# Value banks at attention's seam, weight loads in tiles 6 and 7, and dense experts interleaved by pairs

### What does this kernel compute?

```python
# layer 0: attention with 16 query heads of 128 in 4 groups; 8 token tiles of 128
scores = jnp.einsum('bgqtd,bgksd->bgqts', q, k) / math.sqrt(D)
scores = jnp.where(causal, scores, -jnp.inf)
probs = jax.nn.softmax(scores, axis=-1)
out = jnp.einsum('bgqts,bgksd->btgqd', probs, v).reshape(b, t, G * QPG * D)
return out @ wo
...
# layer 0: feed-forward; all 8 dense basis experts for every token, mixed by a router
probs = jax.nn.softmax(xt @ w_router, axis=-1)
topk_p, topk_idx = jax.lax.top_k(probs, TOPK)
gate = (xt @ w_gate).reshape(T, K, I)
up = (xt @ w_up).reshape(T, K, I)
basis = jax.nn.silu(gate) * up
...
shared = jax.nn.silu(xt @ shared_w_gate) * (xt @ shared_w_up) @ shared_w_down
out = out + shared
...
x = x + ga * _L0_attn_ref(h, ...)
h = _layernorm(x, axis=-1) * (1 + cb) + sb
x = x + gb * _L0_ffn_ref(h, ...)
```

### What was edited?

Four things are moved; no arithmetic is changed.

- The PSUM banks of the value groups around the seam: group 13 goes to bank 3 of the score tensor instead of bank 1, group 15 to bank 1 of the transposes' tensor instead of the shared output bank. The waits follow: score 64 waits for group 11 instead of 13, score 65 for group 13 instead of the residual of tile 2, group 13 for that residual, and groups 13 and 15 for no earlier group. The low half of the groups' output is taken in the same step for group 13 alone, and one step later for the others of tile 3.
- The layout of the weights in the query region: the staging area lies where the queries of tile 4 were, so the gate weights can be loaded from unit 80 on and the up weights at unit 105; their halves are made at steps 98, 102, 115 and 118 instead of 115, 116, 121 and 122, those of the shared weights at 122 instead of 124, of the down weights at 129 instead of 126.
- The experts are cut into single pairs (t, j): three pairs in two steps, instead of five pairs every third step, on all engines.
- GpSimd makes the low half of the down weights ahead of the first tile's basis sum.

```diff
-        wgu_f = slot(6, 7).rearrange("p (k n) -> p k n", k=KE)
+        wgu_f = slot(4, 5).rearrange("p (k n) -> p k n", k=KE)
...
-        wgu = slot(4, 6).bitcast(BF16).rearrange("p (w m k n) -> p w m k n", w=2, m=2, k=KE)
-        wsh = slot(6, 7)[:, 0:1024].bitcast(BF16).rearrange("p (w k n) -> p w k n", w=2, k=KE)
-        wdn = slot(6, 7)[:, 1024:1792].bitcast(BF16).rearrange("p (w k n) -> p w k n", w=2, k=3)
+        wgu = slot(5, 7).bitcast(BF16).rearrange("p (m w k n) -> p w m k n", w=2, m=2, k=KE)
+        wsh = slot(4, 5)[:, 0:1024].bitcast(BF16).rearrange("p (w k n) -> p w k n", w=2, k=KE)
+        wdn = slot(7, 8)[:, 0:768].bitcast(BF16).rearrange("p (w k n) -> p w k n", w=2, k=3)
...
         def pv_bank(G):
 
             if G % 2 and G <= GT - 3:
-                return psS[:, 1, :]
-            return psT[:, 1, :] if G > GT and G % 2 else psO[:, :]
+                return psS[:, 3 if G == GT - 3 else 1, :]
+            return psT[:, 1, :] if G % 2 else psO[:, :]
...
         def pv_before(G):
 
-            if G % 2:
-                return G - 2 if G <= GT - 3 or G > GT + 1 else G - 1 if G < GT else -1
-            return G - 1 if G == GT else G - 2
+            return G - 2 if G not in (GT - 3, GT - 1) else -1
...
+        EXPERT_ORDER = [(t, j) for t in range(NT + 3) for j in range(5)]
+
         def expert_steps(st_):
 
-            return [(st_ - NU - 6) // 3] if NU + 6 <= st_ < NU + 20 and (st_ - NU - 6) % 3 == 0 else []
+            k = st_ - NU - 6
+            return EXPERT_ORDER[-(-3 * k // 2):-(-3 * (k + 1) // 2)] if k >= 0 else []
 
         NSTEP = NU + 23
-        EXPERTS_LEFT = range(len([1 for n_ in range(NSTEP) if expert_steps(n_)]), NT + 3)
+        EXPERTS_LEFT = EXPERT_ORDER[sum(len(expert_steps(n_)) for n_ in range(NSTEP)):]
...
-        WSPLIT = [(NT - 1) * HQ + n_ for n_ in (3, 4, 9, 10, 12, 14)]
+        WSPLIT = [(NT - 2) * HQ + n_ for n_ in (2, 6, 19, 22, 26)] + [NU + 1]
...
-                if u == 7 * HQ - 2:
-                    sp.wait_ge(scores, 7 * HQ)
+                if u == 5 * HQ:
+                    sp.wait_ge(scores, 5 * HQ)
                     sp.dma_start(wgu_f, d["wg"].rearrange("(k p) n -> p k n", p=P)).then_inc(loaded["wgu"], 16)
-                if u == WSPLIT[1] - 1:
+                if u == WSPLIT[1] + 3:
                     sp.wait_ge(w_lo, 2)
                     sp.dma_start(wgu_f, d["wu"].rearrange("(k p) n -> p k n", p=P)).then_inc(loaded["wgu"], 16)
...
+            weights_low(5)
             tree_sum(0)
...
                     act.wait_ge(loaded["wgu"], 16 * (m + 1))
+                    act.wait_ge(scores, (NT - 2 + m) * HQ)
...
                     act.wait_ge(loaded["wdn"], 32)
+                    act.wait_ge(scores, NU)
...
-                if G is not None and lag == (0 if G // NG == TURN - 1 else 1):
+                if G is not None and lag == (0 if G == GT - 3 else 1):
                     dve.wait_ge(oT_hi, G + 1)
...
                     if u == UT:
+                        pe.wait_ge(oT_lo, GT - 4)
+                    if u == UT + 1:
                         pe.wait_ge(oT_lo, GT - 2)
-                    if u == UT + 1:
-                        pe.wait_ge(var_ready, NSPREAD + 1)
...
-                        if G == GT + 1:
-                            pe.wait_ge(pT_lo, chunk_end[UT - 1])
+                        if G == GT - 3:
+                            pe.wait_ge(var_ready, NSPREAD + 1)
...
-            def experts0(t):
-
-                if t == 0:
+            def experts0(t, j):
+
+                if (t, j) == (0, 0):
                     pe.wait_ge(w_lo, 7)
...
             for st_ in range(NSTEP):
                 attention(st_)
-                for t in expert_steps(st_):
-                    experts0(t)
-            for t in EXPERTS_LEFT:
-                experts0(t)
+                for t, j in expert_steps(st_):
+                    experts0(t, j)
+            for t, j in EXPERTS_LEFT:
+                experts0(t, j)
+                if j < 4:
+                    continue
                 for u in EARLY.get(t, []):
```

More of the change, by code:

```diff
@@ L809, in attention @@
                     s.activation(coeffT, norm_bank(i)[:, P:2 * P], ACT.Copy).then_inc(coT_ready, 1)
-            def experts0(t):
[L812 to L822, removed]
+            def experts0(t, j):
+                if t < NT:
+                    p = 5 * t + j
+                    act.wait_ge(pair_ps, p + 1)
+                    if p >= 4:
+                        act.wait_ge(pair_used, p - 3)
+                    s.activation(act0[:, p % 4, :], psS[:, p % 4, 0:256], ACT.Silu) \
+                        .then_inc(silu_ready, 1)
+                if j == 1 and 1 <= t <= NT:
+                    act.wait_ge(mix_T, t)
+                    s.activation(mcT[:, (t - 1) % 2, 0, :], psT[:, 0, 0:384], ACT.Copy).then_inc(mix_hi, 1)
+                if j < 4:
+                    return
                 if t >= 3:
@@ new lines, in experts0 @@
+                if t < NT:
+                    p = 5 * t + j
+                    if j == 3 and t in (5, 6, 7):
+                        queries_and_keys(t - 5)
+                    up = psS[:, p % 4, 256:512]
+                    dve.wait_ge(silu_ready, p + 1)
+                    if j == 0:
+                        dve.wait_ge(c_ready, t + 1)
+                        if t >= 2:
+                            dve.wait_ge(basis_sum, t - 1)
+                    if j < 4:
+                        for kk in (2 * j, 2 * j + 1):
+                            k = slice(kk % 2 * P, (kk % 2 + 1) * P)
+                            ins = v.scalar_tensor_tensor(
+                                out=basis[:, b, kk, :], in0=act0[:, p % 4, k], scalar=c_tok[:, t, kk:kk + 1],
+                                in1=up[:, k], op0=ALU.mult, op1=ALU.mult)
+                    else:
+                        if t >= 2:
+                            dve.wait_ge(mix_T, t - 1)
+                        ins = v.tensor_tensor(mcat[:, b, P:3 * P], act0[:, p % 4, :], up, ALU.mult)
+                    ins.then_inc(pair_used, 1)
@@ L1203, in experts0 @@
+                if j == 1 and t >= 3:
+                    xn_later(2 * NT + t - 3)
+                if j < 4:
+                    return
                 if 1 <= t <= NT:
@@ L1641, in attention, with experts0 @@
                     mm(norm_bank(i)[:, 2 * P:2 * P + NB], coeffT, mixs[:, :], True, True).then_inc(c_ps, 1)
-            def experts0(t):
-                if t == 0:
+            def experts0(t, j):
+                if (t, j) == (0, 0):
                     pe.wait_ge(w_lo, 7)
[L1647 to L1663, removed]
-                        pe.wait_ge(mix_lo, t - 1)
[L1665 to L1688, removed]
-                        if q > 2 * NT:
-                            pe.wait_ge(hT_ready, h_out(q - 1))
-                        norm_T(q, psT[:, 1, 0:E])
@@ new lines, in experts0 @@
+                if t < NT:
+                    pe.wait_ge(hlo_ready, t + 1)
+                    ts_ = slice(t * P, (t + 1) * P)
+                    p = 5 * t + j
+                    if p >= 4:
+                        pe.wait_ge(pair_used, p - 3)
+                    for m in range(2):
+                        for k in range(KE):
+                            if j < 4:
+                                wh, wl = (wgu[:, w_, m, k, j * 256:(j + 1) * 256] for w_ in range(2))
+                            else:
+                                wh, wl = (wsh[:, w_, k, m * 256:(m + 1) * 256] for w_ in range(2))
+                            ins = three(psS[:, p % 4, m * 256:(m + 1) * 256], h_hl[:, 0, k, ts_], h_hl[:, 1, k, ts_],
+                                        wh, wl, k == 0, k == KE - 1)
+                    ins.then_inc(pair_ps, 1)
@@ new lines, in experts0 @@
+                if j == 1 and 2 <= t < NT + 2:
+                    pe.wait_ge(mix_lo, t - 1)
+                    if t == 2:
+                        pe.wait_ge(oT_lo, NGR)
+                    else:
+                        pe.wait_ge(down_read, t - 2)
+                    for c in range(3):
+                        cs_ = slice(c * P, (c + 1) * P)
+                        ins = three(psO[:, 0:E], mcT[:, t % 2, 0, cs_], mcT[:, t % 2, 1, cs_], wdn[:, 0, c, :],
+                                    wdn[:, 1, c, :], c == 0, c == 2)
+                    ins.then_inc(down_ps, 1)
@@ new lines, in experts0 @@
+                if j == 1 and 1 <= t <= NT:
+                    pe.wait_ge(basis_sum, t)
+                    pe.wait_ge(pair_used, 5 * t)
+                    if t == 1:
+                        pe.wait_ge(c_ready, NT - 1)
+                    if t >= 2:
+                        pe.wait_ge(mix_lo, t - 1)
+                    for c in range(3):
+                        ins = te.transpose(psT[:, 0, c * P:(c + 1) * P], mcat[:, (t - 1) % 2, c * P:(c + 1) * P],
+                                           ident[:, :])
+                    ins.then_inc(mix_T, 1)
@@ L1693, in queries_and_keys @@
```

(7 more changed lines are left out.)

### Where does the old version spend its time?

The page is one execution under the profiler, slowest core; times in us unless marked ns, Lnnn a source line. Parts: engine busy times, 40 slices in busy tenths (PEclk is TensorE's granted clock), DMA queues, the critical chain, the costliest instruction groups (busy, mean ns, idle before and its releaser), DMA issues.

```text
span 739.7 us, 12006 instructions
## 1 busy us (share of the span) xinstructions
PE 585.9 (79%) x4251; PEld 374.7 (51%) x4296; DVE 509.7 (69%) x1154; ACT 371.5 (50%) x775; POOL 191.3 (26%) x191
## 2 busy tenths in 40 slices
PE   3866996888897888989989678859763746679997
PEld 1322443656554545545444356647633534557775
DVE  5766776778878699998998723464875525556664
ACT  2443434756767578778887622353333110564342
POOL 3033776434543000000031302242541200430000
PEclk9999997999999899999999999978975655789999
DMA  8400010000001577978999755400177770000000
GB/s 317 188 1 0 29 32 8 1 2 1 2 1 50 108 123 141 172 129 157 178 245 172 128 135 162 204 0 2 48 186 157 99 85 1 1 0 8 15 9 29
DMA packets 173276, 61.53 MB, mean 83 GB/s; under 512 B 161264, under 2 KB 168736, under 8 KB 172448
## 3 DMA queue, kind: packets, MB, share of 16 engines
q1 hardware_dynamic: 164768, 60.22, 36.6%
q10 hardware_dynamic: 8448, 0.53, 0.9%
HBM read 29.27 MB, written 4.19 MB: 45 GB/s over the span
## 4 chain that ended last, share of the span: by engine, by line
PE 44%; DVE 27%; ACT 9%; issue 7%; POOL 4%; DMA 4%; SPq 3%; DVEq 0%; ACTq 0%
PE psS L1453 24%; PE psO L1453 6%; PE psM L1453 5%; PE psT L1453 4%; DVE q_region L1128 2%; POOL q_region L581 2%; PE psT L1569 2%; PE psT L1870 1%; DVE negmax L1111 1%; DMA pt_region<-q_region 1%; DVE wkv_region L1146 1%; ACT wq_region L777 1%; SPq L520 1%; DVE xn L953 1%; DMA packed_heads<-v_region 1%
## 5 line engine op out<-in xcount | busy, mean ns | idle before, releaser
L1453 PE MATMUL psS<-k_region,q_region 128*128 128x512 bf16 (+5 forms) x889 | 170.1, 327 | 17.1 <-POOL q_region L581 5.3
L1453 PEld LDWEIGHTS psS<-k_region,q_region 128*128 128x128 bf16 x896 | 87.5, 102 | 71.3 <-issue 14.5
L777 ACT ACTIVATE wq_region<-psS,negmax 128x128 f32<-128x128 f32 (+7 forms) x128 | 94.9, 741 | 49.6 <-DVE negmax L1111 49.0
L1111 DVE TENSOR_REDUCE negmax<-psS 128x1 f32<-128x128 f32 (+7 forms) x128 | 96.6, 754 | 23.9 <-PE psS L1453 21.7
L1128 DVE SCALAR_TENSOR_TENSOR q_region<-wq_region,rinv,q_region 128x640 bf16<-128x640 f32 (+3 forms) x64 | 70.6, 1105 | 5.4 <-ACT q_region L787 5.2
L1453 PE MATMUL psS<-q_region 128*128 128x256 bf16 (+1 forms) x672 | 65.3, 252 | 2.4 <-issue 2.4
L787 ACT ACTIVATE q_region<-wq_region,rinv 128x640 bf16<-128x640 f32 (+3 forms) x64 | 62.8, 984 | 3.3 <-DMA pt_region<-q_region 3.3
L1453 PE MATMUL psO<-pt_region,v_region 128*128 128x512 bf16 x211 | 57.7, 384 | 5.3 <-DVE wkv_region L1146 4.7
L1453 PEld LDWEIGHTS psS<-q_region 128*128 128x128 bf16 x672 | 54.3, 101 | 10.7 <-issue 2.6
L618 POOL TENSOR_TENSOR wq_region<-wq_region,rinv 128x128 f32<-128x128 f32 (+3 forms) x64 | 46.1, 722 | 49.4 <-DVE rinv L1121 49.4
L588 POOL TENSOR_TENSOR rstd<-ve,mhalf 128x1 f32<-128x1 f32 x16 | 10.6, 666 | 158.3 <-DVE ve L1093 158.3
(11 more groups left out here) (244 smaller groups left out, 1128.7 us busy)
## 6 DMA issues: line engine op xcount, KB each, us to landing
q_region<-in_zeros SPq DMA_DIRECT2D x2, 2048.0 KB, 8.2
pt_region<-in_zeros SPq DMA_DIRECT2D x2, 2048.0 KB, 10.5
q_region<-in_wq SPq DMA_DIRECT2D x1, 2048.0 KB, 12.6
pt_region<-in_wo SPq DMA_DIRECT2D x4, 512.0 KB, 10.4
k_region<-in_w SPq DMA_DIRECT2D x2, 792.0 KB, 5.9
pt_region<-in_wmod SPq DMA_DIRECT2D x1, 1536.0 KB, 15.8
packed_heads<-wq_region SPq DMA_DIRECT2D x2, 768.0 KB, 3.9
q_region<-packed_heads SPq DMA_DIRECT2D x48, 32.0 KB, 2.5
```

Of the source, the lines that this page charges most:

```text
L777: s.activation(probs[:, u % 4, 0:w], psS[:, 2 * (u % 2):2 * (u % 2) + 2, :] .rearrange("p a n -> p (a n)")[:, 0:w], ACT.Exp, bias=negmax[: ...
L1111: v.tensor_reduce(negmax[:, u % 4:u % 4 + 1], psS[:, 2 * (u % 2):2 * (u % 2) + 2, :] .rearrange("p a n -> p (a n)")[:, 0:w], AX.X, ALU.max ...
L1453: return te.matmul(out_, lhsT=lhsT, rhs=rhs, start=start, stop=stop)
```

### How long did it take before?

| | before |
|---|---|
| median of 3 runs | 739.44 us (738.55 to 739.81) |
| the profiled execution's own time | 741.46 us |
| its span in the profile | 739.7 us |
| mean granted TensorE clock | 0.907 |
| TensorE busy | 585.9 us (79%) |
| VectorE busy | 509.7 us (69%) |
| ScalarE busy | 371.5 us (50%) |
| GpSimd busy | 191.3 us (26%) |

### Faster or slower?

New time over old: 0.9765, so faster.

The changed kernel takes 721.34 us (median of four, 720.13 to 723.10) against 739.0 us for the kernel before, measured beside it: a ratio of 0.9765, 95% interval 0.9746 to 0.9784, or 17.7 us less. The forecast was 727 us, 719 to 736.

What follows compares the result with a forecast made beforehand. TensorE, in program order and fed by VectorE, ScalarE and GpSimd, was taken as the bound. Gains of 4.5, 5.0, 1 and 4.0 us sum to 14.5, cut to 12: 739.4 to 727 us, 8 in 10 between 719 and 736.

Steps and rivals of the forecast that it cites:

- Experts: Among the dense experts, TensorE waits 3.49 and 5.38 us on the last tile's chain; smaller batches gain 4.0 of 8.87 us.
- Seam: Where tile 4 begins, new banks remove 6.74 us of TensorE waits and give 2.2 us back: 4.5 us gained.
- The sixth lost to VectorE: In tiles 4 to 7 VectorE is nearly as busy as TensorE, so 14.5 us gained is cut to 12 us.
- Weights: In tile 7, earlier gate and up loads end ScalarE's 6.45 us wait and TensorE's 3.67 and 1.53 us stops: 5.0 us.
- the transposes' wait: Behind the last scores TensorE waits 4.08 us for a transposing DMA; without the weight load there, perhaps 1 us less.
- the unlikely case: In tiles 5 and 6 weight loads meet transposing DMAs, pairs wait behind attention steps: 742 us; chance of slower 0.08.

### Why the forecast held, and where its terms were off

The kernel became 17.7 us faster (739.0 to 721.3 us, ratio 0.9765, interval 0.9746 to 0.9784). The main cause is the order of the dense experts: single pairs between attention's last steps instead of whole tiles of five. It makes the stretch from the first expert pair to layer 1's first product 11.7 us shorter (68.8 to 57.1 us in the traces). The new value banks at the seam give the rest, 5.8 us. Moving the weights about breaks even in the traces; what it is worth in time stays open.

The runs that tell these apart all copy the probabilities of tiles 4 to 7 by plain DMAs instead of transposing them, on both sides of each comparison. With that the kernel before takes 736.1 us and the changed one 719.8 us. That the single parts weigh the same with the transposes themselves is argued from the two traces of the real kernels, not run. The parts undone one by one (10.9, 6.3 and 2.8 us) add up to 20.0 us against 16.3 us for the whole with copies; the 3.7 us between are not explained.

**Experts: right mechanism, a third of the size.** This is the term that was most mis-sized. The forecast was that a chain of the last tile's norm and router steps advances one step per batch of expert work, so smaller batches shorten TensorE's waits on it; it took 4.0 us of two waits of 3.49 and 5.38 us. With the order alone put back to whole tiles the kernel took 730.7 us instead of 719.8 us, and the stretch was 68.8 us again instead of 57.2 us; with the old weights it stayed at 57.2 us. The term was mis-sized for two reasons. First, it counted two waits, but TensorE idled 14.5 us in that stretch, in five waits of over 1 us; with pairs 7.5 us are left. VectorE took 10.8 us from the last tile's variance to its normalised input with five pairs in between, and 1.4 us with pairs. Of the two waits named, only the 3.49 us one went; the one for the router coefficients stayed (5.38 to 5.83 us), merely earlier in time. Second, it left the clock out: the same 426 matmuls were busy 54.3 us at a granted clock of 0.88 and 49.8 us at 0.94. So 4.6 us were won on matmuls that did not change: with tiles the clock fell to 1.2 GHz at the end of the 3.49 us wait and again around the 5.38 us one, with pairs in the 5.8 us wait alone. The Trainium skill, "TensorE: Matmul & The Clock Gate", Part 1, says that the clock is granted by how busy the engine has been; the trace agrees, with 14.5 us idle at 0.88 and 7.5 us at 0.94.

**Seam: right in the waits, the clock left out.** The forecast was 6.74 us of waits gone and 2.2 us of new ones, 4.5 us. The traces show 5.8 us: 4.0 us less idle, and 1.8 us less busy on the same matmuls, because the clock, which had fallen to 1.2 GHz during the longest wait, now stayed at 2.4 GHz (granted 0.93 before, 1.00 after). Group 15's wait shrank from 4.66 to 0.99 us. The new wait, group 13 for the residual of tile 2, is 1.43 us and cost nothing: TensorE had waited 1.62 us for GpSimd right behind it, and that wait is gone. With the old banks alone put back the kernel took 726.1 us, 6.3 us more (8.0 us by the ratios to the kernel before).

**The sixth lost to VectorE: wrong.** 2.5 us, a sixth of the sum, were taken off because VectorE is nearly as busy as TensorE in tiles 4 to 7. With the old seam put back the kernel is 5.8 us behind at unit 75 and as far behind at unit 127. A lead gained at the seam moves every engine earlier alike; VectorE's busy share does not eat it.

**Weights: the step that failed.** The forecast was 5.0 us from TensorE's stops of 3.67 and 1.53 us in tile 7, both put down to ScalarE's 6.45 us wait for GpSimd, and 1.0 us from the transposes' wait, with nothing lost; that the loads, now in tiles 5 and 6, might meet the DMAs there was kept for the unlikely case. Both happened. ScalarE's wait is gone, and so is the 1.53 us stop. But the 3.67 us one hung on VectorE and not on ScalarE, and 1.86 us of it are left: VectorE had run slowly beside GpSimd's subtractions, and part of this still happens. In the traces units 124 to 127 with what follows up to the first expert take 5.4 us less, and tiles 5 to 7 up to unit 124 take 5.0 us more, 3.8 us of it in tile 5, where ScalarE waits 3.3 us for a buffer whose DMA stands behind the 1 MB gate load. With one sixteenth of that load the kernel took 714.8 us instead of 719.8 us, and ScalarE's 3.3 us wait was gone. With the old places and times of the weights put back it took 722.6 us: 2.8 us more by the medians, 4.4 us by the ratios to the kernel before, 0.2 us by the two traces up to layer 1. From unit 75 to the first expert pair the changed kernel took 172.0 us with copies, and the kernel before, with the old places, 169.5 us. So no gain of 6 us was seen; what the weights are worth, between nothing and about 4 us, stays open.

The sum was 14.5 us before the discount, the traces' 18.0 us and the measured time's 17.7 us: experts +7.7 us and seam +1.3 us over their terms, weights 5.5 us under theirs by the traces, the discount 2.5 us too much. The range of 719 to 736 us held because the errors went both ways: that the total came out well is in part luck.

### What carries over to other kernels?

Where, as here, dense work is interleaved with a serial chain on engines that run in program order, the batch size between two chain steps sets the chain's speed on every engine: price it by all the idle time and slow-clock time of the stretch, not by the one or two longest waits. A bulk load that is moved out of one stage lands in another: look there for short DMAs whose buffers are waited for, and count what they lose behind it. A lead won at one wait can be kept whole, as the 5.8 us of the seam were up to the experts; look for later waits on something that did not move, and do not discount it by another engine's busy share.

### What did the runs show of the hardware?

A 1 MB load among 384 KB copies between buffers delayed the copies behind it by 3 to 4 us. The slices of 18 us around it show the 16 DMA engines only 70 to 80% busy, but in the 12 us of the load itself they were full (0.94 is the granted clock, 1.12 the DMA share, in which a packet counts where it starts):

```profile
280.00:292.00 12.00, 9.73 (x56) 5.15 (x55) 8.44 (x14) 7.50 (x14) 0.00 (x0) 0.94 1.12 243
```

The loss went away with one sixteenth of the load in the same place, and also with the load elsewhere.

Transposing DMAs and plain copies of the same bytes, in 256-byte pieces, cost the kernel nearly the same: the kernel before differs by 0.4% between the two.

VectorE can run at half its speed beside GpSimd's subtraction of weights. Two equal VectorE operations in the trace before, the second while GpSimd runs the row below them:

```profile
400.76 1.27 DVE L1128 SCALAR_TENSOR_TENSOR q_region<-wq_region,rinv,q_region 128x1024 bf16<-128x1024 f32 x1
...
404.81 2.68 DVE L1128 SCALAR_TENSOR_TENSOR q_region<-wq_region,rinv,q_region 128x1024 bf16<-128x1024 f32 x1
407.42 2.20 DVE L953 TENSOR_SCALAR xn<-x,mv,rstd 128x256 f32<-128x256 f32 x1
```
```profile
404.29 5.18 POOL L596 TENSOR_TENSOR q_region<-q_region 128x1024 bf16<-128x1024 f32 x2
```

The normalised input took 2.20 us here and 0.40 us in the trace after, where GpSimd had finished. Not every operation beside such a subtraction is slowed: an equal one at 375.92 us took 1.27 us while GpSimd subtracted for 1.05 us of it. So part of TensorE's 3.67 us wait in tile 7 was not the program's order but this slowing; the 1.86 us that are left after the change stand behind another such operation of 2.68 us, beside the shared weights' subtraction. The Trainium skill, "GPSIMD Engine Reference", section 8 (Key points), says that GpSimd shares its SBUF interfaces with VectorE and that they contend when VectorE has two SBUF inputs; the trace agrees, 1.27 against 2.68 us, and gives the size.
